# Attention: the low parts of the weights subtracted by VectorE instead of GpSimd, and one ScalarE cast moved

### What does this kernel compute?

```python
q = (hidden_states @ Wq.T).reshape(bsz, q_len, NH, HD).transpose(0, 2, 1, 3)   # NH = 32, NKV = 8, HD = 128
k = (hidden_states @ Wk.T).reshape(bsz, q_len, NKV, HD).transpose(0, 2, 1, 3)
v = (hidden_states @ Wv.T).reshape(bsz, q_len, NKV, HD).transpose(0, 2, 1, 3)
...                                                                            # q and k are rotated
scores = jnp.einsum('bgrqd,bgkd->bgrqk', qg, k) / jnp.sqrt(jnp.asarray(HD, q.dtype))
attn = jax.nn.softmax(scores.astype(jnp.float32), axis=-1).astype(q.dtype)
out = jnp.einsum('bgrqk,bgkd->bgrqd', attn, v)
return out @ Wo.T
```

### What does the change do?

GpSimd has no work left in the attention. VectorE takes the subtractions for all six projection tiles and all four output tiles of a step, at fixed places in its order. In ScalarE's order the cast of the tile ("w", 1, 2) comes before the first copy of the transposed probabilities and the second softmax instead of after them. The semaphore for the two subtractions that VectorE did in the last step goes away.

```diff
             def _(act):
...
                         split(("w", 1, 1), ("o", 0), ("o", 1))
+                        split(("w", 1, 2))
                     elif att:
                         soft(n, 0)
-                        split(("w", 1, 1), ("o", 0), ("o", 1))
+                        split(("w", 1, 1), ("o", 0), ("o", 1), ("w", 1, 2))
                         pT_out(n)
                         soft(n + 1, 1)
                     else:
-                        split(("w", 1, 1))
-                    split(("w", 1, 2), ("o", 2))
+                        split(("w", 1, 1), ("w", 1, 2))
+                    split(("o", 2),)
...
             def _(dve):
...
+                def low_w(s, j):
+                    after(dve, whi_done, tile_at(s, j) + 1)
+                    dve.tensor_tensor(w_lo[j % 2][:, :], w_stage.buffers[j % 2][:, :], w_hi[j % 2][:, :].bitcast(F32),
+                                      ALU.subtract).then_inc(wlo_done, 1)
+
+                def low_o(s, r):
+                    after(dve, wohi_done, s * HEADS + r + 1)
+                    dve.tensor_tensor(wo_lo[:, r, :], o_stage[r % 2][:, :], wo_hi[:, r, :].bitcast(F32),
+                                      ALU.subtract).then_inc(wolo_done, 1)
...
                         top_of(n, 0)
                         normalize(n)
                     if nxt:
+                        low_w(s + 1, 1)
+                    if att:
+                        low_o(s, 0)
+                        low_o(s, 1)
+                    if nxt:
                         rope_out(s + 1, 1 - par, 0)
+                    if att and not turn:
+                        top_of(n + 1, 1)
+                    if nxt:
+                        low_w(s + 1, 2)
                     if att:
                         if not turn:
-                            top_of(n + 1, 1)
-                            if not nxt:
-                                low_o(dve, s, 1, wolo_dve)
                             normalize(n + 1)
                         top_of(n + 2, 2)
                         o_split(n)
+                        low_o(s, 2)
+                        low_o(s, 3)
                         normalize(n + 2)
                     if nxt:
+                        low_w(s + 1, 3)
                         rope_out(s + 1, 1 - par, 2)
                     if att:
...
                         add(qt, n, 0, nxt)
                         normalize(n + 3)
+                    if nxt:
+                        low_w(s + 1, 4)
...
                         add(qt, n + 1, 1, nxt)
+                    if nxt:
+                        low_w(s + 1, 5)
...
                         add(qt, n + 2, 2, nxt)
+                    if nxt > 1:
+                        low_w(s + 2, 0)
```

More of the change, by code:

```diff
@@ L620, in attention_stage @@
         wohi_done, wolo_done = sem("at_wohi_done"), sem("at_wolo_done")
-        wolo_dve = sem("at_wolo_dve")
         ahead = sem("at_ahead")
@@ L719, in step @@
                             r, ahead = (what[1] + 2) % HEADS, (what[1] + 2) // HEADS
-                            if nxt:
+                            if ahead == 0 or nxt:
                                 after(sp, wolo_done, s * HEADS + what[1] + 1)
[L722 to L726, removed]
                                 load_o(s + ahead, g + ahead, r)
                 steps(sp, first, step)
[L730 to L754, removed]
             @block.scalar
@@ L947, in step @@
                         o_split(n)
+                        low_o(s, 2)
+                        low_o(s, 3)
                         normalize(n + 2)
                     if nxt:
+                        low_w(s + 1, 3)
                         rope_out(s + 1, 1 - par, 2)
                     if att:
-                        if not nxt:
-                            low_o(dve, s, 3, wolo_dve)
                         top_of(n + 3, 3)
@@ L988, in _ @@
                 dve.wait_ge(rope_in, 16)
-                steps(dve, lambda: None, step)
+                steps(dve, lambda: low_w(0, 0), step)
             @block.tensor
@@ L1043, in outputs @@
                     banks = out_banks(b, nxt)
-                    if b == 0 and nxt:
+                    if b == 0:
                         after(pe, wolo_done, (s + 1) * HEADS)
-                    elif b == 0:
-                        after(pe, wolo_done, s * HEADS + HEADS // 2)
-                        pe.wait_ge(wolo_dve, HEADS // 2)
                     for r in range(HEADS):
```

### What does the profiler show before the change?

How to read it: one execution, slowest core, us unless ns; L and a number is a source line. 1 busy time by engine, 2 the same in 40 slices (tenths; PEclk the granted TensorE clock), 3 DMA queues, 4 the chain that set the end, 5 groups by cost and what they waited for, 6 DMA issues and landing times. The chain is left out here.

```text
span 3196.4 us, 38209 instructions
## 1 busy us (share of the span) xinstructions
PE 2877.8 (90%) x13385; PEld 2335.5 (73%) x13385; DVE 1687.9 (53%) x2915; ACT 998.1 (31%) x2062; POOL 1014.7 (32%) x442
## 2 busy tenths in 40 slices
PE   6777499999989999998999999999999878649999
PEld 5555377777777777777777777777777667538888
DVE  5999654554544454455454446555444547662332
ACT  3443332333232333223332223333322323541111
POOL 3443233343333343333343333344333300141110
PEclk9999699999999999999999999999999979779999
DMA  4221032232222232222232222223222110110000
GB/s 93 47 49 40 28 93 73 74 95 74 78 66 73 72 94 78 76 75 66 67 92 85 72 74 72 66 86 92 72 72 72 60 53 1 40 60 27 27 26 27
DMA packets 55368, 206.90 MB, mean 65 GB/s; under 512 B 6880, under 2 KB 7136, under 8 KB 53216
## 3 DMA queue, kind: packets, MB, share of 16 engines
q1 hardware_dynamic: 55264, 205.52, 21.5%
HBM read 197.11 MB, written 8.39 MB: 64 GB/s over the span
## 5 line engine op out<-in xcount | busy, mean ns | idle before, releaser
L741 POOL TENSOR_TENSOR at_wlo<-at_wstage,at_whi 128x1024 fp32r<-128x1024 f32 x192 | 478.0, 2490 | 1374.9 <-ACT at_whi L764 1374.9
L1006 PE MATMUL at_proj<-qr_xhi,at_whi 128*128 128x512 f32 x1536 | 636.9, 415 | 57.5 <-POOL at_wlo L741 53.2
L1008 PE MATMUL at_proj<-qr_xhi,at_wlo 128*128 128x512 f32 x1536 | 612.4, 399 | 0.0
L1007 PE MATMUL at_proj<-qr_xlo,at_whi 128*128 128x512 f32 x1536 | 611.1, 398 | 0.0
L1006 PEld LDWEIGHTS at_proj<-qr_xhi,at_whi 128*128 128x128 f32 x1536 | 291.7, 190 | 135.0 <-issue 53.3
L1007 PEld LDWEIGHTS at_proj<-qr_xlo,at_whi 128*128 128x128 f32 x1536 | 291.6, 190 | 70.6 <-issue 7.4
L1008 PEld LDWEIGHTS at_proj<-qr_xhi,at_wlo 128*128 128x128 f32 x1536 | 290.9, 189 | 70.2
L733 POOL TENSOR_TENSOR at_wolo<-at_ostage,at_wohi 128x1024 fp32r<-128x1024 f32 x126 | 312.3, 2499 | 33.6 <-ACT at_wohi L770 33.5
L1054 PE MATMUL at_out<-at_wohi,at_ohi 128*128 128x512 f32 x1008 | 314.6, 394 | 9.0 <-DVE at_wolo L733 7.0
L1054 PE MATMUL at_out<-at_wohi,at_olo 128*128 128x512 f32 x1008 | 313.5, 393 | 0.0
L1054 PE MATMUL at_out<-at_wolo,at_ohi 128*128 128x512 f32 x1008 | 312.3, 391 | 0.0
(11 more groups left out here) (262 smaller groups left out, 4798.2 us busy)
## 6 DMA issues: line engine op xcount, KB each, us to landing
at_wstage<-in_w_qkv_dram SPq DMA_DIRECT2D x192, 512.0 KB, 3.6
at_ostage<-in_w_o_dram SPq DMA_DIRECT2D x128, 512.0 KB, 3.9
cv_x<-in_x_dram SPq DMA_DIRECT2D x32, 512.0 KB, 6.5
out_dram<-h SPq DMA_DIRECT2D x16, 512.0 KB, 2.6
fn_w_lo_raw<-in_w_t_dram SPq DMA_DIRECT2D x8, 512.0 KB, 7.0
fn_qka_lo_raw<-in_qka_t_dram SPq DMA_DIRECT2D x5, 512.0 KB, 5.9
sc_fhi_raw<-in_dft_fwd_dram SPq DMA_DIRECT2D x4, 512.0 KB, 7.4
sc_chi_raw<-in_lag_cos_dram SPq DMA_DIRECT2D x2, 512.0 KB, 9.7
```

The costliest lines, as they stand in the source:

```text
L741: pool.tensor_tensor(w_lo[j % 2][:, :], w_stage.buffers[j % 2][:, :], w_hi[j % 2][:, :].bitcast(F32), ALU.subtract).then_inc(wlo_done, 1)
L1006: pe.matmul(proj[:, j % 2, :], hi[:, w], x_hi[:, k, :], start=(k == 0), stop=False)
L1007: pe.matmul(proj[:, j % 2, :], hi[:, w], x_lo[:, k, :], start=False, stop=False)
L1008: last = pe.matmul(proj[:, j % 2, :], lo[:, w], x_hi[:, k, :], start=False, stop=(k == KT - 1))
```

### How fast was the old version?

| what | value |
|---|---|
| time, median of 3 runs | 3199.29 us (3191.82 to 12855.53) |
| the profiled execution's span | 3196.4 us |
| its own time | not given apart from the span |
| mean granted TensorE clock | 0.956 of full speed |
| busy: PE, DVE, ACT, POOL | 90%, 53%, 31%, 32% of the span |
| L741, POOL, low parts of projection weights | 192 of 2490 ns mean, 478.0 us |
| L733, POOL, low parts of output weights | 126 of 2499 ns mean, 312.3 us |
| PE idle before L1006 (projection), ended by POOL's low part | 53.2 us |
| DVE idle before L880 (rotation), ended by PE | 275.2 us |

### What happened to the run time?

The edit saved 1.8% of the run time.

| | before | after |
|---|---|---|
| time, median | 3200.32 us (4 runs, 3191.82 to 12855.53) | 3138.37 us (4 runs, 3134.97 to 3140.78) |
| ratio of after to before | | 0.9816, 95% interval 0.9800 to 0.9832 |
| span of the profiled execution | 3196.4 us | 3137.8 us (its time: 3139.69 us) |
| mean granted TensorE clock | 0.956 | 0.958 |
| VectorE busy in the span | 1687.9 us | 1899.7 us |

The outlier of 12855.53 us in the runs of before is left out of the ratio.

What follows compares the result with a forecast made beforehand. TensorE was taken to bound the attention stage. 48 us from low-part waits and some 10 from probability waits, less about 5 of new waits, gave about 53 us gained: 3146 us, between 3122 and 3174.

Steps and rivals of the forecast that it cites:

- the case within 2%: Whole kernel: time within 2% of before, chance 0.68; faster by over 2% had 0.25, slower 0.07.
- The largest term: Attention stage: ending TensorE's waits for the low part of a projection weight gains 48 us.
- The wait, 1.5 us in each of 32 steps: Attention, TensorE waiting for a projection weight's low part: earlier cast and VectorE's faster subtraction gain 48 us.
- The probability waits, 10 us: Attention, TensorE waiting for normalized probabilities, 12.2 us from 600 to 2300 us: some 10 us gained.
- New waits, 5 us: Waits that the change itself adds: about 5 us taken off the gain.
- VectorE has room: VectorE, busy about half of some 2150 us, fits 318 subtractions of 1.22 us, about 388 us more.
- the second maximum: VectorE in each head: three subtractions, 3.65 us, go in front, yet the maximum is ready at about the same time.
- The mechanism: One head: VectorE's scaling, 1.65 us inside GpSimd's 5.21 us of subtractions, makes second softmax, third cast and low part late.
- The strongest way to the other side: VectorE's fixed order: subtraction awaiting a late cast holds maximum and normalization; 3 us a head, 96 lost, 48 gained, about 3247 us.

### Why was the prediction right?

**The main cause.** TensorE waited once in nearly every step for one thing, the low part for the third projection, because ScalarE cast that weight only behind the second softmax, which itself came late. Moving the cast alone, with GpSimd still subtracting, took the kernel from a step of 66.48 us to 64.78 and to 3149.4 us, 0.985 of the time before; both parts together give 64.74 us and 0.9816. Between the first and the 32nd step the whole change gained 55.3 us, and the cast alone returns 47.5 of them. Handing the subtractions to VectorE with the cast in its old place returned 20.2 us, so the two overlap and do not add: 47.5 and 20.2 are 67.7.

**The time: 3146 us predicted, 3138.37 measured.** The sum was 48 us from the wait, 10 us from waits for probabilities, less 5 us for new waits, 53 us in all; the profiled executions differ by 58.6 us. The fall of 1.84% is the case within 2%, to which the prediction gave 0.68. The largest term was right in its cause; that the total came so near is in part luck, as the terms show.

- *The wait, 1.5 us in each of 32 steps.* The size came out near by two errors that cancel. A step lost 1.74 us, not the 1.49 recorded in front of TensorE's matmul: TensorE's weight load, which starts ahead of the matmul, showed the gap of 1.72 us. And there were 28 such waits, not 32 (the trace of before has 28 of 1.3 to 1.9 us). 28 times 1.74 is 48.7 us.
- *The probability waits, 10 us.* This term was wrong. In the whole attention they stood at 14.9 us before and 15.6 after. Nearly all of it lies in the three turns (the last step of a quarter, in which the rows of the next are prepared) and in the last step of all, where the kernel's order puts no projection beside the softmax; the wait of 2.93 us at each turn is 2.94 after.
- *New waits, 5 us.* Only small ones appeared: 0.52 us for a low part and 0.70 us for probabilities in one step, and 0.75 us for probabilities in the last.
- *What came instead.* No term named the other 6.6 us of the 55.3. Three single steps that were long before gave 5.6 us more than the 1.74 of a plain step: the second step behind the first turn and behind the second (68.73 and 67.35 us, both 64.74 after), and the first behind the third (69.19, and 64.99 after). In the first two it was GpSimd's hold. With the cast alone they still took 66.7 us each, because GpSimd held a sum on VectorE (2.98 us in the first) and TensorE waited 1.76 us; with VectorE's subtractions alone, GpSimd empty, they took 65.89 us, a plain step of that kernel. The third was mostly the cast's place: 65.91 us with the cast alone, 68.61 with VectorE's subtractions alone. The turns gave a net 1.6 us, but one rose by 2.4 us and another fell by 3.9, and no run explains these. The 3.3 us that are left of the 58.6 lie before the first of these steps and from the 32nd on.

**VectorE has room.** The prediction put 388 us more work on VectorE. All 320 subtractions, two of which it had before, took 384.9 us (234.3 and 150.6), but its busy time rose by only 211.8 us. Most of the difference is that the operations which GpSimd had held became short: the normalization's mean fell from 1141 to 692 ns, 57 us over 128, and the small scaling's from 676 to 170 ns, 65 us over 128. The prediction also found that the second maximum, with three subtractions put in front of it, is ready at about the same time: its scaled value was there 11.45 us into the step read, against 12.02 before.

**The mechanism.** The prediction named the held scaling as what made the softmax and the cast late. With only the scaling moved to ScalarE, cast and GpSimd as before, the kernel took 3165.36 us, a step 65.15 us, and TensorE's wait in the step read fell from 1.49 to 0.18 us. So the hold is shown to be the delay: TensorE waited because the softmax was held and the cast stood behind it, and taking away either clears most of the wait. What the prediction did not say is that the cast's move alone nearly suffices in a plain step, where the held scaling and the 2.4 us subtraction then fit in front of TensorE.

**The strongest way to the other side.** It was that VectorE's fixed order would stand still behind a late cast. It happens, but only with the cast in its old place: with VectorE's subtractions alone it stood 2.51 us in front of the cast, TensorE lost 0.93 us a step to the late normalization, and the kernel took 3173.08 us, still less than before. With the cast early, VectorE never meets it unfinished in a plain step.

### What carries over to other kernels?

When an engine waits once per step for a value, look at where in the producers' fixed order the first link stands before making a link faster: here an early cast, with the same work on the same engines, was worth 47.5 of the 55.3 us that the whole change gained from the first to the 32nd step. Read the list of waits per step and by place; a total hides that some waits, as those at the turns here, have other causes and stay. Work moved to a busier engine can cost it less than its durations say, if the engine that gave it up had been holding it.

### What did the runs show of the hardware?

A VectorE operation of four columns took 170 ns, or 1650 when GpSimd's subtraction was under way, and ended 0.02 us after it. Sums of two operands in SBUF were held as well (128x512: 0.69 us free, 2.98 held), while the maximum, which reads PSUM, took 0.68 us beside a busy GpSimd. The Trainium skill, page "SBUF — State Buffer", section "Who interferes with whom", says that a VectorE operation with two SBUF inputs contends with a GpSimd operation that reads SBUF, that one in a 2-port mode contends with GpSimd too, and that the later of the two blocks entirely rather than slows down. The durations here agree; that the small scaling runs in such a mode is shown by no run.

Whether a held operation got in between two subtractions that follow each other hung on its start. In the kernel with the cast alone, the same 128x512 sum, beside the same two subtractions, took 0.87 us when it was started 2.09 us into them, and they 5.21; started 2.33 us into them, it took 2.98 us, and they 4.77. By these starts and durations the first slipped in at the border between the two and held GpSimd up by 0.44 us, while the second missed the border and stood through a whole subtraction. In the kernel with the scaling on ScalarE the sum of that same long step started 2.22 us into them, got in, and the step was a plain one:

```profile
1042.24 5.21 POOL L733 TENSOR_TENSOR at_wolo<-at_ostage,at_wohi 128x1024 fp32r<-128x1024 f32 x2
...
1044.46 0.72 DVE L890 TENSOR_TENSOR at_k<-at_k,at_turned 128x512 f32<-128x512 f32 x1
```

A tenth of a microsecond of phase thus decided whether the sum took 0.72 or 2.98 us, and with the cast alone the missed border left that step 1.95 us longer than a plain one (66.73 against 64.78). In the kernel before, the sum took 2.97 us in the step of 68.73 us named above, and 0.86 to 0.99 in the plain steps.

The subtraction of 128x1024 took 2.41 us on GpSimd and 1.22 on VectorE. The Trainium skill, page "GPSIMD Engine Reference", section "4.1 Engine selection", puts GpSimd at about half of VectorE's speed for operations with two inputs; the trace agrees. Once the cast was early, a plain step with GpSimd's subtractions and its holds took only 0.04 us more than one with VectorE's (64.78 against 64.74).
